# GpSimd's split of the next node features is moved ahead of its layer-0 deviation work, and the raw features are loaded one graph further ahead

**Profiler page.** How to read it: one execution, slowest core, us unless ns; L and a number is a source line. 1 busy time by engine, 2 the same in 40 slices (tenths; PEclk the granted TensorE clock), 3 DMA queues, 4 the chain that set the end, 5 groups by cost and what they waited for, 6 DMA issues and landing times.

```text
span 630.7 us, 12203 instructions
## 1 busy us (share of the span) xinstructions
PE 618.8 (98%) x4256; PEld 574.4 (91%) x4256; DVE 533.7 (85%) x1375; ACT 315.2 (50%) x651; POOL 359.5 (57%) x453
## 2 busy tenths in 40 slices
PE   8999999999999999999999999999999999999995
PEld 6898999999999999999999999999999999999984
DVE  6689898897989889787897989888788897988986
ACT  4554363555536545464554536545364554636534
POOL 1657274673837658284683836648284682834642
PEclk9999999999999999999999999999999999999999
DMA  9411101304031040401304021040400404020001
GB/s 289 178 35 69 66 2 45 123 2 167 2 117 51 1 168 2 167 2 35 134 1 167 1 92 77 2 168 1 165 2 22 148 1 167 2 82 20 35 1 68
DMA packets 12501, 45.35 MB, mean 72 GB/s; under 512 B 1556, under 2 KB 3607, under 8 KB 10391
## 3 DMA queue, kind: packets, MB, share of 16 engines
q1 hardware_dynamic: 11744, 43.79, 19.2%
q10 hardware_dynamic: 694, 0.79, 0.4%
HBM read 36.18 MB, written 8.39 MB: 71 GB/s over the span
## 4 chain that ended last, share of the span: by engine, by line
PE 89%; DVE 6%; ACT 2%; issue 1%; DMA 1%; POOL 0%; POOLq 0%; DVEq 0%; ACTq 0%
PE bank L343 40%; PE bank L389 12%; PE bank L391 7%; PE bank L311 7%; PE bank L332 4%; PE bank L328 4%; PE bank L327 4%; PE bank L462 2%; PE bank L465 2%; PE bank L461 2%; PE bank L449 2%; DVE p_lo L755 1%; DVE shared L814 1%; PE bank L402 1%; PE bank L522 1%
## 5 line engine op out<-in xcount | busy, mean ns | idle before, releaser
L343 PE MATMUL bank<-y_hi,alpha_hi 128*128 128x256 f32 (+1 forms) x512 | 145.0, 283 | 1.3 <-POOL alpha_lo L1121 0.7
L343 PE MATMUL bank<-y_hi,alpha_lo 128*128 128x256 f32 (+1 forms) x512 | 144.6, 282 | 0.0
L343 PE MATMUL bank<-y_lo,alpha_hi 128*128 128x256 f32 x512 | 144.2, 282 | 0.0
L1063 POOL TENSOR_SCALAR var<-mv 128x2 f32<-128x2 f32 x64 | 18.6, 290 | 173.6 <-DVE mv L911 157.4
L343 PEld LDWEIGHTS bank<-y_hi,alpha_hi 128*128 128x128 f32 x512 | 97.4, 190 | 3.5 <-POOL alpha_lo L1121 0.9
L343 PEld LDWEIGHTS bank<-y_hi,alpha_lo 128*128 128x128 f32 x512 | 97.1, 190 | 0.6
L343 PEld LDWEIGHTS bank<-y_lo,alpha_hi 128*128 128x128 f32 x512 | 97.3, 190 | 0.0
L1121 POOL TENSOR_TENSOR alpha_lo<-alpha,alpha_hi 128x512 fp32r<-128x512 f32 x60 | 93.2, 1553 | 5.0
L633 ACT ACTIVATE xw<-bank 128x256 f32<-128x256 f32 x64 | 24.4, 382 | 120.2 <-PE bank L389 118.0
L343 PE MATMUL bank<-v_hi,p_hi 128*128 128x258 f32 x256 | 74.8, 292 | 0.2 <-DVE p_lo L755 0.2
L343 PE MATMUL bank<-v_hi,p_lo 128*128 128x258 f32 x256 | 72.4, 283 | 0.0
(11 more groups left out here) (145 smaller groups left out, 1800.1 us busy)
## 6 DMA issues: line engine op xcount, KB each, us to landing
adj_sb<-in_adj_t_dram SPq DMA_DIRECT2D x16, 1024.0 KB, 6.2
x_sb<-in_x_dram SPq DMA_DIRECT2D x16, 512.0 KB, 4.9
out_dram<-shared SPq DMA_DIRECT2D x15, 512.0 KB, 3.0
xt<-in_x_t_dram SPq DMA_DIRECT2D x14, 512.0 KB, 6.9
xt<-in_x_t_dram SPq DMA_DIRECT2D x4, 256.0 KB, 5.3
shared<-in_w_all_dram ACTq DMA_DIRECT2D x2, 256.0 KB, 4.2
out_dram<-shared SPq DMA_DIRECT2D x2, 256.0 KB, 2.1
shared<-in_wq_bq_dram SPq DMA_DIRECT2D x1, 257.0 KB, 9.0
```

Source lines behind the costliest of these rows:

```text
L343: last = pe.matmul(dst[:, 0:y.shape[-1]], a[:, j, nodes(t)], y[:, j, :], start=(j == 0 and n == 0), stop=(j == T - 1 and n == 2))
```

**Timings so far.**

| quantity | value |
|---|---|
| median of 3 runs | 632.57 us (632.12 to 633.13) |
| the profiled execution's own time / its span | 632.52 / 630.7 us |
| busy TensorE / VectorE / GpSimd / ScalarE | 618.8 (98%) / 533.7 (85%) / 359.5 (57%) / 315.2 us (50%) |
| chain that ended last, TensorE's share | 89% |
| GpSimd, longest total wait | 157.4 us in 32 waits, for VectorE's `mv` (L911) |
| mean granted TensorE clock over the span | 0.998 of full |
| granted clock from 624 to 630 us, TensorE with no instruction | 0.81 |

**Computes.**

```python
def layer0(X, A):                       # GNN, 3 hops
    Xw = X @ Wv + bv
    sj, si = Xw @ aw[:d, 0], Xw @ aw[d:, 0]
    e = leaky_relu(sj[:, None, :] + si[:, :, None] + ab[0], 0.2)
    alpha = A * exp(e)
    transition = alpha / (sum(alpha, -1, keepdims=True) + 1e-12)
    H, Xk = 0, X
    for k in range(3):
        H = H + Xk @ Wk[k] + bk[k]
        Xk = einsum('bij,bjd->bid', transition, Xk)
    return relu(H)

def layer1(x, adj):                     # attention weighted by adj
    q, k, v = x @ Wq.T + bq, x @ Wk.T + bk, x @ Wv.T + bv
    w = adj * exp(einsum('bqd,bkd->bqk', q, k))
    return einsum('bqk,bkd->bqd', w / sum(w, 2, keepdims=True), v)

x = layernorm(x + layer0(x, adj))
x = layernorm(x + layer1(x, adj))
```

**Patch.**

`xt_split` handles graph `it+3` in step `it` instead of graph `it+2`, and stands behind `x1_bv` and ahead of the two `layer0_scale` calls, where it waits for `w0s_done` of graph `it+2` (the projections of the same step). Before, it stood at the head of the following step, behind these `layer0_scale` calls. In step -1 it stands behind `layer0_scale`. The load of the raw features of graph `it+3` is issued at the head of step `it`.

```diff
@@ sync engine: loads
             load_x(1, 1)
+            sp.wait_ge(xt_lo_ready, T)
+            load_xt(0, 2)
 
             def step(at):
+                if at.live(3):
+                    wait(sp, xt_lo_ready, at.done(1))
+                    load_xt(at.slot(3), at.graph(3))
                 if at.live(0) and at.live(2):
-                    wait(sp, xt_lo_ready, at.done(0))
-                    load_xt(at.slot(2), at.graph(2))
                     wait(sp, r_ready, at.tile(0, T - 1))
                     load_x(at.slot(2), at.graph(2))
@@ GpSimd
             def xt_split(at):
 
-                if at.is_step(-1):
-                    ...
-                    return
-                wait(pool, xt_loaded[at.slot(2)], at.loads(2))
-                wait(pool, w0s_done, at.done(1))
+                wait(pool, xt_loaded[at.slot(3)], at.loads(3))
+                wait(pool, w0s_done, at.done(2))
                 pool.sem_inc(passed, 1)
                 for c in range(C):
-                    split = hi(xt_hi[:, c, :], xt[:, at.slot(2), c, :])
+                    split = hi(xt_hi[:, c, :], xt[:, at.slot(3), c, :])
                 split.then_inc(xt_hi_ready, T)
-                wait(pool, xt_hi_ready, at.done(2))
+                wait(pool, xt_hi_ready, at.done(3))
                 for c in range(C):
-                    split = pool.tensor_tensor(xt_lo[:, c, :], xt[:, at.slot(2), c, :], plain(xt_hi[:, c, :]), ALU.subtract)
+                    split = pool.tensor_tensor(xt_lo[:, c, :], xt[:, at.slot(3), c, :], plain(xt_hi[:, c, :]), ALU.subtract)
                 split.then_inc(xt_lo_ready, T)
...
             def step(at):
-                if at.live(2) and not at.is_step(-2):
-                    xt_split(at)
+                if at.is_step(-1):
+                    second_xt_split(at)
                 if at.live(1):
                     ...
                         pool.tensor_tensor(x1_bv[:, t, :], x1[:, t, :], bv1_row[:, :], ALU.add).then_inc(x1_bv_ready, 1)
+                if at.live(0) and at.live(3):
+                    xt_split(at)
                 if at.live(1):
                     layer0_scale(at, 0)
                     layer0_scale(at, 1)
+                if at.is_step(-1):
+                    xt_split(at)
```

**Predicted.** The prediction took TensorE, 98% busy, to bound the kernel: 13 stops of 5.05 us add 66 us, giving 698 us, and lost clock adds 6 us, giving 704 us, with a range of 692 to 720 us.

**Outcome.** New time over old: 1.1455, so slower.

The changed kernel takes 724.53 us (723.21 to 725.55) against 632.57 us: slower by 92 us, ratio 1.1455, 95% interval 1.1442 to 1.1467. The profiled execution has a span of 721.4 us.

What follows compares the result with a forecast made beforehand.

Steps and rivals of the forecast that it cites:

- nothing to win: GpSimd's split already ended at 308.87, long before the next step's projections, so a sooner split shortens no wait of TensorE.
- the path of the loss: Split to about 306.5, deviation to 307.65, VectorE's norm from 307.7, last u0 at 308.85; TensorE waits at u0's transposes.
- the size of the stop: TensorE stands about 5.0 us before the transposes of u0, in 13 steps: 13 x 5.05 = 66 us.
- The step that failed: Standstill may lower TensorE's granted clock: if half the steps lose some 1 us of its work, 6 us come on top.
- The strongest way to no slowdown: First deviation precedes the split's release, split hides in GpSimd's idle time, time stays 632 us; chance within 0.2% 0.02.

**Why the prediction missed: the stops were forecast, the cost of the clock was put far too low.**

The change puts GpSimd's split of the next raw features ahead of `layer0_scale`, which makes the inverse deviations of layer 0. The prediction said 704 us, 692 to 720; the kernel takes 724.5 us against 632.6 us before.

**The main cause** is that the split of 3.9 us, begun only when the projections of the same step are through, stands between VectorE and the deviation that VectorE needs next, so that TensorE stops for 5.0 us or more once in each of 13 steps, and afterwards works at half clock for a while. With the split put behind the deviations again, and the earlier load kept, the kernel took 632.2 us: the whole 92 us hang on that place. With the changed order kept and TensorE given 40 transposes in each stop, whose result is overwritten, the granted clock stayed up and the kernel took 701.6 us: 69 us are the waiting, and the other 23 us are the clock.

**Right: nothing to win.** The prediction held that a sooner split shortens no wait of TensorE. With the split sooner and the deviations not held up, the time was that of before (ratio 0.9994). In the step read GpSimd no longer waited 1.22 us for the load, and waited 2.25 instead of 1.13 us for `alpha`.

**Right: the path of the loss.** The path foretold was: split, deviation, VectorE's first norm, `u0` of tile 3 (the projection with its bias, made by VectorE), and `si_rows` (TensorE's transposes of `u0`). It is the one in the trace. In one step, in us from the start of the span, the variance begins at 304.22, when the split has ended, the norm at 305.43, after VectorE has stood for 5.73 us, `u0` ends at 306.57, and `si_rows` begins at 306.62. `u0` needs nothing from GpSimd; it only stands behind the norm in VectorE's order. The Trainium skill, "PSUM — Partial Sum Buffer", section "Engine vs sequencer instructions", says that the queues of ScalarE, VectorE and GpSimd are strict FIFO. The trace agrees: VectorE did nothing in these 5.73 us, though the projection that `u0` needs was through at 300.17.

**Nearly right: the size of the stop.** The prediction took 5.05 us a step, 66 us in all. TensorE's longest waits, 13 of them, were 5.02 to 5.55 us in the changed kernel. The period from one `si_rows` to the next grew by 5.26 us (43.25 us in the run with the 40 transposes, whose clock stayed up, against 37.99 us before), and the whole came to 69 us. That is 3 of the 20 us by which the forecast was too low.

**Wrong: the clock.** The step that failed is "If half of the steps lose some 1 us of TensorE's work by that, 6 us come on top": that a stop costs clock was right, but the term was far too small. The granted clock fell at all 13 stops, not at half of them, and cost 23 us in place of 6, some 1.8 us a stop; that is the other 17 of the 20 us. The row at hand, a clock of 0.81 in the last 6 us without matmuls, showed that the clock falls when TensorE stands, but not for how long work goes on at half clock once it resumes, and that is what costs: in the step read, the slices of 1 us from 306 to 311 had 0.88, 0.50, 0.50, 0.50 and 0.91, which is 1.7 us of lost work. The Trainium skill, "TensorE: Matmul & The Clock Gate", table "Terms", puts the penalty at about the time spent at the lower clock times (1 - K/N), where K of every N clock pulses are passed; that is one half of it at half clock. The trace roughly agrees: the step that follows this stop took 44.77 us, 1.5 us over the 43.25 us with the clock held up. The 13 stops of one execution differed: the clock of the 8 us behind them was 0.62 to 0.83, and where another stop followed, the step took 1.2 to 2.8 us over those 43.25 us.

**The strongest way to no slowdown** was that VectorE's norm would not depend on the deviation in time, so that the split hides in GpSimd's idle time. It did not come: GpSimd's order put the split first, as the prediction said, and the 11.2 us in which GpSimd stood idle lay ahead of the projections' end, where the split may not begin.

**What to carry to other kernels.**

Work that has slack must not be put, on an engine that works in order, ahead of a short result that another engine waits for next: here a split of 3.9 us, put right behind the projections that free its buffer, stood ahead of a deviation of 1.1 us, and it stopped VectorE and TensorE, neither of which was waiting for the split. When a change makes a TensorE that bounds the kernel stop, price the stop twice: its length, and the work at half clock behind it, which here was another third of it (23 us on 69 us). The second price is not always paid: stops of 5.0 us paid it 13 times of 13, stops of 2.1 us 5 times of 13. Look at the granted clock in slices behind each stop, since busy time hides it: a matmul of 0.42 us in place of 0.28 counts as busy.

**What the runs showed of the hardware that was not expected.**

The clock can fall after TensorE has resumed work, not only while it stands. In one step of the changed kernel it was full through the stop of 5.02 us and fell within 0.2 us of TensorE's taking up its work again, and one more step was like it. In the other 11 it fell while TensorE still stood, up to 3.5 us before the work was resumed. With the split put between the two deviations the fall came in one step 1.7 us after the stop: TensorE resumed at 80.94, and in the midst of matmuls without a gap their time rose from 0.28 to 0.42 us at 82.6.

A stop much shorter than that is enough. With the split put between the two deviations, TensorE stopped for 2.06 to 2.15 us a step, and in the profiled execution the clock fell to half at 5 of the 13 stops, which cost about 1.4 us each; stops of the same 2.14 us kept it or lost it. What decides between them was not found: the runs show only that the length of the stop alone does not. The outcomes are no mere scatter, though: in the changed kernel the mean clock of the 8 us behind a stop went 0.62, 0.72, 0.79, 0.80, 0.82, 0.83 over six stops in a row, and then 0.63, 0.73, 0.79, 0.81 over the last four. The Trainium skill, "TensorE: Matmul & The Clock Gate", Part 1, says that the window of the monitor behind the clock gate is free-running and does not reset when the kernel starts; that would fit equal stops with unequal ends, but no run here tests it.
